# Moving the two halves of a deferred softmax division to other chunks of an attention loop

**Profiler page.** How to read it: one execution, slowest core, us unless ns; L and a number is a source line. 1 busy time by engine, 2 the same in 40 slices (tenths; PEclk the granted TensorE clock), 3 DMA queues, 4 the chain that set the end, 5 groups by cost and what they waited for, 6 DMA issues and landing times.

```text
span 3163.6 us, 40144 instructions; the slowest of 8 cores (3135.8 to 3163.6 us)
## 1 busy us (share of the span) xinstructions
PE 2352.9 (74%) x10368; PEld 1023.6 (32%) x10368; DVE 1372.3 (43%) x3448; ACT 1574.1 (50%) x3465; POOL 141.3 (4%) x266
## 2 busy tenths in 40 slices
PE   0267778687795877778777677877778687787887
PEld 0123334233342433334333233433334233332433
DVE  0435434453344444434554443445434444453424
ACT  0144482744826265382653538265382635628374
POOL 0000000000000000000000000000000000000000
PEclk9976859568596866858668685866858686595866
DMA  7420203002020200202002020200202011020200
GB/s 149 103 70 21 91 6 108 4 21 91 7 107 6 83 29 15 97 7 95 16 18 94 13 101 6 81 31 17 95 7 97 16 56 56 8 105 6 69 4 30
DMA packets 63127, 160.88 MB, mean 51 GB/s; under 512 B 6722, under 2 KB 6978, under 8 KB 62530
## 3 DMA queue, kind: packets, MB, share of 16 engines
q1 hardware_dynamic: 46066, 105.88, 10.1%
q0 software_dynamic: 16848, 52.45, 5.6%
HBM read 119.51 MB, written 37.75 MB: 50 GB/s over the span
## 4 chain that ended last, share of the span: by engine, by line
PE 50%; DVE 13%; DMA 12%; ACT 9%; ACTq 7%; issue 6%; DVEq 3%; SPq 0%; POOLq 0%
PE ps L627 15%; PE ps L653 8%; PE ps L724 8%; PE ps L474 7%; PE ps L736 7%; ACTq L123 6%; DMA x_tm<-x 5%; ACT pe_buf L668 4%; DMA wqk<-w2bf 4%; PE ps L566 3%; DVEq L123 3%; ACT zln L548 2%; DVE stt L294 2%; DVE stt L296 2%; PE ps L428 1%
## 5 line engine op out<-in xcount | busy, mean ns | idle before, releaser
L668 ACT ACTIVATE pe_buf<-ps,ebias_sb 128x128 bf16<-128x128 f32 (+4 forms) x2056 | 789.9, 502 | 286.8 <-PE ps L653 283.8
L682 DVE TENSOR_TENSOR pe_buf<-pe_buf,tripo_sb 128x128 bf16<-128x128 bf16 x1624 | 345.3, 223 | 835.7 <-ACT pe_buf L668 785.8
L627 PE MATMUL ps<-pe_buf,v_st 128*65 128x128 bf16 (+3 forms) x2272 | 549.9, 398 | 148.9 <-DVE pe_buf L682 147.0
L653 PE MATMUL ps<-q_fm,k_st 64*128 64x384 bf16 (+3 forms) x1696 | 457.3, 415 | 264.6 <-ACT pe_buf L668 252.0
L474 PE MATMUL ps<-xn_fm,wqk 128*128 128x512 bf16 x2048 | 458.7, 380 | 52.3 <-DMA wqk<-w2bf 48.2
L627 PEld LDWEIGHTS ps<-pe_buf,v_st 128*65 128x65 bf16 x2272 | 280.9, 159 | 424.8 <-issue 357.4
L486 ACT CAST q_fm<-ps 128x512 bf16<-128x512 f32 x128 | 75.0, 586 | 602.1 <-PE ps L474 602.1
L653 PEld LDWEIGHTS ps<-q_fm,k_st 64*128 64x128 bf16 x1696 | 119.6, 101 | 581.4 <-issue 568.5
L474 PEld LDWEIGHTS ps<-xn_fm,wqk 128*128 128x128 bf16 x2048 | 195.3, 98 | 313.0 <-issue 93.2
L285 DVE BATCH_NORM_STATS2 stbn<-x_tm 128x6 f32<-128x512 f32 x64 | 43.7, 683 | 551.9 <-DMA x_tm<-x 551.9
L724 PE MATMUL ps<-wout_sb,o_fm 128*128 128x512 bf16 x1024 | 258.1, 410 | 1.1 <-DMA o_fm<-o_stage 1.1
(11 more groups left out here) (52 smaller groups left out, 1647.2 us busy)
## 6 DMA issues: line engine op xcount, KB each, us to landing
wqk<-w2bf SPq DMA_DIRECT2D x128, 512.0 KB, 4.1
x_tm<-x SPq DMA_DIRECT2D x16, 2048.0 KB, 9.0
out<-outhf POOLq DMA_DIRECT2D x128, 256.0 KB, 2.3
o_fm<-o_stage POOLq DMA_DIRECT2D x128, 64.0 KB, 1.9
k_st<-w POOLq DMA_DIRECT2D x2, 2048.0 KB, 17.3
w2bf<-k_st SPq DMA_DIRECT2D x2, 2048.0 KB
wv_sb<-wv POOLq DMA_DIRECT2D x1, 2048.0 KB, 18.1
wout_sb<-wout POOLq DMA_DIRECT2D x1, 2048.0 KB, 18.2
```

The costliest lines, as they stand in the source:

```text
L627: slp=slp, first=pv_first[hh], lastp=lastp: e.matmul(out=psum[ob][0:65, c0:c0 + cw], lhsT=vsl, rhs=pe_buf[:, 512 * slp + (c0 - qsp):512 * ...
L653: qsk=qsk, w=w, ksl=ksl: e.matmul(out=psum[b][:, 0:w], lhsT=ksl, rhs=q_fm[base2:base2 + 64, pr2 * 512 + qsk:pr2 * 512 + qsk + w], start=Tr ...
L668: sl_pe=sl_pe, ecol=ecol: e.activation(out=pe_buf[:, 512 * sl_pe + a0 - qsk:512 * sl_pe + a1 - qsk], in_=psum[b][:, a0 - qsk:a1 - qsk], fu ...
L682: tsel=tsel, mw=ta1 - m0: e.tensor_tensor(out=pe_buf[:, 512 * sl_pe + m0 - qsk:512 * sl_pe + m0 - qsk + mw], in0=pe_buf[:, 512 * sl_pe + m ...
```

**Timings so far.**

| | before |
|---|---|
| median of 2 runs | 3163.4 us (3162.4 to 3164.41) |
| the profiled execution's own time | 3165.25 us |
| its span, slowest core | 3163.6 us (cores 3135.8 to 3163.6) |
| PE busy | 2352.9 us, 74% |
| ACT busy | 1574.1 us, 50% |
| DVE busy | 1372.3 us, 43% |
| mean granted TensorE clock | 0.728 of full speed |
| chain that ended last | PE 50%, DVE 13%, DMA 12%, ACT 9%, ACT's queue 7% |
| matmuls that spread the denominators (L566) | 256 |

**Reference program.**

```python
# per block of 512 queries: its own 512 keys and the 512 before them
scores = jnp.einsum('bhnqd,bhnkd->bhnqk', qb, k2) * scale
valid = (delta >= 0) & (delta <= win)
scores = jnp.where(valid, scores + slopes * delta, -jnp.inf)
p = jax.nn.softmax(scores, axis=-1)
out = jnp.einsum('bhnqk,bhnkd->bhnqd', p, v2)
...
x = x + _L0_attn_ref(xn, w_in, w_out) + _L0_ffn_ref(xn, weight_q, weight_scale, bias)
```

**Modification.** In the loop over a group's chunks, the first half of the previous group's division is listed behind chunk 0 instead of chunk 1, and the second half behind chunk 2 instead of the last but one. With 8 chunks, the last but one is chunk 6; with 4 chunks it is chunk 2 already, so there only the first half moves. What the two halves compute is unchanged, and so is the division of the last group of a tile, which stands behind the loop.

```diff
                     if len(pending) > 3:
                         for it in pending.pop(0):
                             emit_pv(it)
-                    if ci == 1:
+                    if ci == 0:
                         flush_div_a(2)
-                    if ci == len(chunks) - 2:
+                    if ci == 2:
                         flush_div_b(2)
```

**Outcome.** New time over old: 0.9891, so faster.

| | before | after |
|---|---|---|
| median | 3165.58 us (8 runs) | 3135.23 us (10 runs) |
| ratio, 95% interval | | 0.9891 [0.9879, 0.9902] |
| profiled span, slowest core | 3163.6 us | 3129.9 us |
| mean of the eight cores' spans | 3150.9 us | 3117.3 us |
| granted TensorE clock, median of each die | 0.725, 0.727 | 0.773, 0.773 |

The last two lines are worked out from the traces of all cores, from a tile's first score matmul to its last matmul of the attention. Twelve 8-chunk tiles a core give 12 x 2.28 = 27.4 us of the 33.6 us by which the mean span fell; the four others give 1.7 us.

What follows compares the result with a forecast made beforehand. PE's order and its one wait for ACT were taken to set the group's period of about 12.7 us. A net loss of 0.3 us in each of 112 groups, less in 4-chunk tiles, made about 30 us: 3193 us, range 3150 to 3232.

Steps and rivals of the forecast that it cites:

- PE's order and this one stop set the period: In a group of 8 chunks, PE's order and its 2.18 us wait for ACT set the period of about 12.7 us.
- The stop: PE's 2.18 us wait after the first V product; forecast to stay, with PE resuming 1.0 us earlier.
- The change removes no work: Over the whole group: work is only reordered, 1.2 to 1.3 us of PE work moving behind PE's wait.
- The cost of the new order: Per group on PE: net loss 0.2 to 0.3 us, perhaps 0.1 more for an accumulator; 0.3 us taken.
- The 1.05 us of spreading matmuls only change place.: On PE in each group: the matmuls spreading the denominators move but still take 1.05 us.
- The other side: Accumulators back four chunks earlier, six banks not four: half the 2.18 us wait vanishes in 84 groups, about 3075 us; over 2% faster 0.07.

**Why the prediction was wrong.**

The main cause of the gain is the move of the second half out of the tail of the group, which does two things that gain little each alone and much together. It takes the two matmuls that spread the denominators, which use one row of the array, out of the middle of PE's unbroken run, and the granted clock in the 8-chunk attention rises from 0.533 to 0.646. And it takes the division's copies on ACT, and its multiplications on DVE, from ahead of the last chunk's exps and masks, so that the last products with V can use that clock. Shown by crossing the two: with the clock raised in the old order (128 rows of the array under the same matmuls, 127 of them zeros) the kernel took 0.9965 [0.9952, 0.9978] of the time before; with the second half listed behind the last chunk, the copies out of the tail and the clock low in the mean, 0.9985 [0.9958, 1.0013], which is not told from 1; with both, by a way that neither moves the first half nor frees an accumulator early, 0.9884 [0.9851, 0.9917]; the change itself 0.9891 [0.9879, 0.9902]. The same shows in the length of one group, as a median over the later groups of the 8-chunk tiles: 12.71 us before at the low clock, 12.59 with the clock raised alone, 12.75 with the copies moved alone where the clock stayed low, 12.11 with both. Two idle copies on ACT, put back into the tail of the changed kernel, left its clock at 0.77 and took most of the gain away (0.9981 [0.9941, 1.002]).

- **"PE's order and this one stop set the period" of a group.** Right for the kernel before: 12.71 us a group, clock 0.50. The stop is PE's wait while ACT takes the logarithms and exponentials of the first half.
- **"The change removes no work", so the sum held every matmul at its length of before.** This is the step that failed: it put the clock at nothing, and with it the place of the copies at the end of a group. The last eight products of a group took 2.43 us before and 1.59 us in a group after whose clock was up by then. What was forecast as a loss of 0.3 us a group became a gain of 0.33 us.
- **The stop.** That it would stay, and that PE would stand until the first exp of the group's second chunk, was right: 2.69 us after against 2.18 us before. That more PE work would stand behind it was right too.
- **The cost of the new order, forecast at 0.3 us a group.** Mis-sized. With the first half moved alone, groups at the low clock kept their 12.71 us, so the cost was 0.0. In the changed kernel one group whose clock rose only at the stop had 12.82 us from one pair of spreading matmuls to the next, about 0.1 us more. The forecast let PE resume 1.0 us earlier, and charged the scores and the first product that move behind the stop with 1.2 to 1.3 us. With the first half moved alone PE resumed 0.84 us earlier and came to the second chunk's products 1.82 us after the stop, against 0.98 us before: 0.84 us more, and nothing lost.
- **"The 1.05 us of spreading matmuls only change place."** True of their own time, and the place was the point: with them in the middle, in the old order, the clock stayed at its lower level through 248 of 288 groups; with them at the start of the run it rose for part of all 288.
- **The other side, "accumulators come back four chunks earlier and six banks let half of the stop vanish".** The side was right by luck, for the reason was wrong. The stop did not shrink (2.69 us after), and the kernel with 128 rows and the second half behind the last chunk, which gives the accumulators back later than before, gained as much (0.9884).
- **Size.** The mean span of the cores fell by 33.6 us, 27.4 us of it in the 8-chunk attention: 2.28 us a tile, about 0.33 us in each of 7 groups. It is well under the 0.84 us that the last products can give, since the clock rose in time for them in some groups only: of 288 periods from the fifth to the eighth group of the 8-chunk tiles on all cores, 85 had a mean clock over 0.7 and a median of 12.01 us, the other 203 a median of 12.66 us. The 4-chunk tiles, where the spreading matmuls did not move, kept their clock (0.578 and 0.576).

What stays open: some 4.5 us of the mean span's fall lie outside the attention and were not followed up; that part, which the edits hardly touch, took 1549.6 to 1554.1 us in the traces of the eight kernels. That the rows in use are what mattered is shown for one row against 128; nothing between was tried, and what the chip counts is not claimed. The copies on ACT were shown to cost by themselves, the multiplications on DVE were not tried alone. And with one row and the second half behind the last chunk the clock rose for part of 199 of 288 groups, 40 before, for a reason that was not followed up: so the copies were not moved at an unchanged clock over the whole kernel, only in the groups that stayed low.

**What to carry to other kernels.**

Before summing a reorder by durations, look at the granted clock of the stretch: where it is at its lower level, every matmul duration is conditional, and a reorder can change it without touching a matmul. Thin helper matmuls (here one row, 1.05 us a group) were better placed next to a stop than in the middle of a dense run; feeding them 128 rows, zeros in all but one, raised the clock as well, at 1.06 us for the pair. And a faster engine pays only if what feeds its last instructions is early enough: look at what stands ahead of the last chunk on the other engines.

**What was not expected of the hardware.**

- The same matmuls at the same place, with as many columns and the same result, raised the mean granted clock from 0.73 to 0.78 when they fed 128 rows instead of 1, although 127 rows held zeros. By the profile PE was busy 10.13 of 12.70 us in a group of before at clock 0.50, and 9.39 of 12.60 and 8.34 of 12.70 us in groups with 128 rows, at 0.64 and 0.77: busy time does not tell which of them gets the clock.
- The full clock came late and outlived its use: in a group of the changed kernel it stood at 0.50 for the first 6.30 us, 0.97 for the last products, and 1.00 through 3.70 us in which PE was busy 0.59 us.
